# Holding back all but the first loads of an eight-core transformer kernel until the early weights have landed

### What does this kernel compute?

```python
x = x + _L0_attn_ref(_layernorm(x, axis=-1), ...)        # 8 heads, two value halves combined with lambda
x = x + _L0_xattn_ref(_layernorm(x, axis=-1), ctx_1024, ...)  # 3 rounds of slot attention with a GRU cell
x = x + _L0_ffn_ref(_layernorm(x, axis=-1), ...)         # 8 experts of 256, the best 2 chosen
x = x + _L1_attn_ref(_layernorm(x, axis=-1), ...)        # 8 heads that share one K and V, causal
x = x + _L1_xattn_ref(_layernorm(x, axis=-1), ctx_1024, ...)  # 16 heads, keys with strides 1, 2, 4, 8
x = x + _L1_ffn_ref(_layernorm(x, axis=-1), ...)         # 8 experts, soft gate with a threshold
```

### What was edited?

On SyncE, the tokens of the first two chains are issued, then the engine waits for the early weights and issues the rest. On ScalarE, the early weights are issued, the table load and the first exponential come next, then a wait for the early weights, and then the fused and the GRU weights are issued. The orders of the engines stay the same.

```diff
@@ sync @@
-            for k in range(NCH):
+            load_tokens(0)
+            load_tokens(1)
+            sp.wait_ge(early_loaded, 16)
+            for k in range(2, NCH):
                 load_tokens(k)
             for k in range(NCH):
                 load_context(k)
@@ scalar @@
             act.dma_start(early[:], a["early"]).then_inc(early_loaded, 16)
+            act.wait_ge(set_vec, 1)
+            f(warm[:], mhalf[:, 0:1], ACT.Exp)
+            act.wait_ge(early_loaded, 16)
             act.dma_start(fused[:, 0:sum(FUSED.values())], a["fused"]).then_inc(fused_loaded, 16)
             act.dma_start(gru[:], a["gru"]).then_inc(fused_loaded, 16)
-            act.wait_ge(set_vec, 1)
-            f(warm[:], mhalf[:, 0:1], ACT.Exp)
```

### What does the profiler show before the change?

How to read it: one execution, slowest core, us unless ns; L and a number is a source line. 1 busy time by engine, 2 the same in 40 slices (tenths; PEclk the granted TensorE clock), 3 DMA queues, 4 the chain that set the end, 5 groups by cost and what they waited for, 6 DMA issues and landing times.

```text
span 311.4 us, 5827 instructions; the slowest of 8 cores (307.0 to 311.4 us)
## 1 busy us (share of the span) xinstructions
PE 281.0 (90%) x1938; PEld 220.9 (71%) x1938; DVE 237.9 (76%) x930; ACT 194.4 (62%) x652; POOL 87.4 (28%) x120
## 2 busy tenths in 40 slices
PE   0699998899898988999999999999999998877994
PEld 0465454466896977899999997986799876545441
DVE  3865857867877777999745996975357698999985
ACT  1159998478889897586652115345779583654543
POOL 0455302465211011158342100201113123002344
PEclk9999999799999999999999999999999999999999
DMA  6993000000000000000000000000000000000001
GB/s 130 271 354 113 0 0 2 0 1 4 0 2 0 1 3 0 2 1 2 0 2 0 3 0 3 0 2 0 0 3 0 3 0 2 1 0 2 1 17 51
DMA packets 3941, 7.61 MB, mean 24 GB/s; under 512 B 447, under 2 KB 2555, under 8 KB 3784
## 3 DMA queue, kind: packets, MB, share of 16 engines
q1 hardware_dynamic: 3480, 6.15, 6.5%
q10 hardware_dynamic: 432, 1.10, 1.5%
HBM read 6.72 MB, written 0.52 MB: 23 GB/s over the span
## 4 chain that ended last, share of the span: by engine, by line
PE 66%; DVE 17%; ACT 9%; DMA 3%; issue 2%; POOL 2%; SPq 0%; DVEq 0%
PE PM L627 9%; PE PM L667 5%; PE PM L655 4%; PE PM L589 4%; PE PM L590 4%; PE PM L591 4%; PE PM L687 4%; PE PM L562 4%; DMA m_h<-in_x_dram 3%; PE PM L559 3%; PE PM L822 2%; PE PM L448 2%; ACT b_p L889 2%; PE PM L679 2%; DVE xn L1310 2%
## 5 line engine op out<-in xcount | busy, mean ns | idle before, releaser
L627 PE MATMUL PM<-wdn,m_h 128*128 128x128 f32 x256 | 31.1, 275 | 0.0
L627 PEld LDWEIGHTS PM<-wdn,m_h 128*128 128x128 f32 x256 | 30.0, 192 | 0.5 <-issue 0.5
L1030 ACT ACTIVATE b_p<-PM,b_nm 128x128 f32<-128x128 f32 x64 | 22.7, 379 | 12.2 <-DVE b_nm L1506 12.1
L1004 ACT ACTIVATE m_h<-PM 128x512 f32<-128x512 f32 x32 | 18.9, 597 | 9.6 <-PE PM L591 8.4
L1479 DVE SCALAR_TENSOR_TENSOR xc<-PM,m_w,xc 128x128 f32<-128x128 f32 x56 | 19.1, 346 | 6.0 <-PE PM L627 4.8
L1209 POOL TENSOR_TENSOR m_h<-m_h 128x512 f32<-128x512 f32 x16 | 17.8, 1124 | 16.4 <-ACT m_h L1004 16.4
L562 PEld LDWEIGHTS PM<-m_h 77*128 77x128 f32 x144 | 20.5, 191 | 1.4
L1219 POOL TENSOR_TENSOR b_p<-b_p,b_rs 128x512 f32<-128x512 f32 x8 | 8.3, 1040 | 47.0 <-DVE b_rs L1515 47.0
L562 PE MATMUL PM<-m_h 77*128 77x128 f32 x144 | 21.5, 276 | 0.0
L889 ACT ACTIVATE b_p<-PM,a_nm 128x128 f32<-128x128 f32 x64 | 18.8, 482 | 4.0 <-DVE a_nm L1346 4.0
L1506 DVE TENSOR_REDUCE b_nm<-PM 128x4 f32<-128x512 f32 x16 | 11.0, 689 | 11.1 <-PE PM L667 11.1
(11 more groups left out here) (295 smaller groups left out, 875.3 us busy)
## 6 DMA issues: line engine op xcount, KB each, us to landing
staging<-in_L_ffn_w_up_dram SPq DMA_DIRECT2D x2, 512.0 KB
wdn<-in_L_ffn_w_down_dram SPq DMA_DIRECT2D x1, 1024.0 KB
m_h<-in_x_dram SPq DMA_DIRECT2D x4, 128.0 KB, 9.4
staging<-in_L_attn_Wq_dram SPq DMA_DIRECT2D x1, 512.0 KB
wo<-in_L_attn_Wo_dram SPq DMA_DIRECT2D x1, 512.0 KB
fw<-in_L_ffn_expert_w_dram SPq DMA_DIRECT2D x1, 512.0 KB
out_dram<-xc SPq DMA_DIRECT2D x4, 128.0 KB, 1.7
b_p<-in_fused_dram ACTq DMA_DIRECT2D x1, 448.0 KB, 7.9
```

The lines of the kernel that those rows point to most:

```text
L627: last = mm(ch.PB[:, f, (e % 4) * 128:(e % 4) * 128 + 128], ch.m_h[:, 2 * e + k, b * T:b * T + T], wdn[:, 2 * e + k, :], start=(k == 0), s ...
L1004: f(ch.m_hj[:, j, :], ch.PB[:, j % 2, :], ACT.Relu).then_inc(B["relu_r"].sem, 1)
L1030: last = f(ch.b_p[:, j, :], ch.PB[:, h, i * T:i * T + T], ACT.Exp, bias=ch.b_nm[:, j:j + 1], accum_out=ch.b_sum[:, j:j + 1])
```

### What were the times without the change?

| | |
|---|---|
| median of 3 runs | 314.14 us (312.65 to 314.67) |
| span of the profiled execution, slowest core | 311.4 us (cores 307.0 to 311.4) |
| TensorE busy | 281.0 us, 90% of the span |
| VectorE, ScalarE, GpSimd busy | 237.9, 194.4, 87.4 us |
| DMA, GB/s in the first five of 40 slices (7.8 us each) | 130, 271, 354, 113, 0 |
| issue of early, fused, GRU weights on ScalarE | 0.74, 1.18, 1.65 us |
| issue of tokens; of context; of late weights on SyncE | from 0.74; from 2.90; from 8.20 to 14.94 us |
| first TensorE work | 10.2 us |
| first use of late weights (line 1142) | 30.8 us, no idle time before it |

### Faster or slower?

The kernel now needs 0.59% more time.

| | before | after |
|---|---|---|
| median of 13 runs | 314.39 us | 315.68 us |
| ratio, with its 95% interval | | 1.0059 (1.0035 to 1.0083) |
| spans of the eight cores in the profiled execution | 307.0 to 311.4 us | 307.8 to 313.8 us |
| VectorE starts `b_p<-early` (the step behind the GRU load), over the cores | 8.66 to 12.08 us, mean 10.43 | 9.76 to 12.73 us, mean 11.45 |
| from there to the second group of score matmuls (the first group of six 64x512 matmuls) | 9.73 to 9.98 us | 9.73 us on four cores, 11.50 to 11.79 us on the other four |

What follows compares the result with a forecast made beforehand. The prediction took the kernel's start as bound by its loads; the 2 us sooner early weights are lost waiting for GRU, which shifts everything by +1 us: 314.1 + 1 = about 315 us, predicted 315.0, range 312.5 to 317.5 us.

Steps and rivals of the forecast that it cites:

- second gate: VectorE's fused-weight step and TensorE's fourth step wait for the GRU load, predicted to land near 13 us, against 12.05.
- early start: Chain a and TensorE's first three steps begin sooner, as the early weights land at about 5.8 us, 2 us sooner.
- the first one: The wait for the early weights at the kernel's start, landing at 7.9 us before, predicted at about 5.8 us.
- 1.4 MB in 7 us: Bytes to move from 5.8 us until GRU is complete: roughly 2 us of latency and 5 us at 267 GB/s.
- the same +1 us: Everything behind the GRU load's wait shifts by about +1 us, taking 314.1 to about 315 us.
- slow start: Part of the early weights' 7.2 us stays: the first 5 us moved only 83 GB/s, DMA engines 66% busy.
- the other side: Contention explains all: early weights land near 4 us, GRU near 10.5 us, both waits end 1.5 us sooner, 312.5 us total.
- The half us that the forecast took off the early start: At the start ScalarE issues two loads ahead of its lambda exponential, costing some 0.5 us.
- The late weights: Their loads end some 1.5 us later, near 27 us, still ahead of their use at 30.8 us.

### Why the forecast held, and what it left out

The forecast was 315.0 us, one us more than before, and the kernel took 315.68 us. Its mechanism, a later GRU load at the second gate, was right and had about the forecast size. That the whole came out so near is in part luck: two effects of TensorE's clock that the forecast left out, one at the start and one near the end, worked against each other.

**Main cause: the GRU weights are issued about 4 us later and land later than the early start can use.** VectorE's `b_p` step and TensorE's first matmuls with `b_p` wait for the fused and GRU weights; the forecast said that this second gate would take back what the first one gives, and that was right. Before the change GRU landed 0.0 to 0.5 us ahead of the `b_p` step on each core, and only two of eight cores waited for it; after the change all eight did, for 1.39 to 2.21 us. Over the eight cores the landing of the early weights moved from 6.2 to 4.9 us on average (forecast: 5.8 us; 5.3 us on the slowest core), and the `b_p` step from 10.43 to 11.45 us, latest 12.73 us (forecast: about 13). On the slowest core 1.4 MB moved from 5.3 to 12.7 us, at 185 GB/s; the forecast had 1.4 MB in 7 us.

With only the hold on ScalarE (fused and GRU weights wait for the early weights, SyncE issues everything at once; the table load and the first exponential stay ahead of them) the kernel took 320.65 us and `b_p` started at 13.49 us on average: GRU was then issued behind all tokens and nearly all of the context, just ahead of the late weights. With only the hold on SyncE (tokens of the last two chains, context and late weights wait for the early weights, fused and GRU weights go out at once) it took 314.33 us, level with 314.76 us for the kernel before, and `b_p` started at 10.42 us. So the loss hangs on ScalarE's hold, and SyncE's hold, worth nothing by itself, takes back about 5 us of it. Where `b_p` starts sets where the bulk of the work begins: on all eight cores before, the way from it to the second group of score matmuls (the first six in a row of 64x512) takes 9.73 to 9.98 us.

**What the forecast left out: TensorE's clock.** It took everything behind the gate as moved by the same +1 us. After the change TensorE starts sooner (7.83 us on the slowest core, 10.20 us before) but runs dry: up to 2.06 us idle until GRU has landed. On four of eight cores the low clock then lasted longer: the first four score matmuls took 3.20 to 3.21 us, and the way from `b_p` to the second group 11.50 to 11.79 us. Averaged over the cores this adds 0.83 us (10.70 against 9.87 us) to the gate's 1.02 us; in a second execution of the same kernel it was one core of eight, and 0.22 us. With the same loads and two matmuls in the idle stretch whose result is overwritten, all eight cores took 9.73 or 9.74 us. The mean span over all cores and runs on one chip was 310.05 us before, 311.42 us changed and 310.77 us changed with the stretch filled, so of 1.4 us the idle stretch is about half and the later gate the other half. Over the six profiled executions of this study, 16 cores idled 1.4 us or more ahead of the `b_p` matmuls, and 10 of them showed the late rise; of the other 32 cores none did. What decides among the 16 is open. The Trainium skill, "TensorE: Matmul & The Clock Gate", section "What's actually happening", states that the low clock is the default and that activity releases it; the durations agree, 1.06 us against 0.59 us for the same pair of matmuls.

**The slow start was read from one core, and the cores differ.** The forecast took the core on which the early weights needed 7.2 us, held part of that for a slow start that stays, and kept for the other side the reading that it was contention altogether. The runs lie between. A part stays: in each of the six executions the quickest core needed 3.6 to 3.9 us, whatever was held back. The rest was contention, and not on every core: with the fused and GRU loads issued right behind the early weights, 8 of 16 cores needed 5.6 to 7.4 us (kernel before, and only SyncE's loads held); with these two held, none of 32 needed over 5.4 us, even with SyncE's loads let go (3.8 to 5.2 us). So what made the early weights late were above all the fused and GRU loads of the same queue. The Trainium skill, "DMA: Bandwidth & Descriptors", section "Queues, rings and completion order", states that an engine takes the descriptors of a ring in their order; by that order alone loads behind the early weights should not delay them, and the measurement says that they do. By what path is not shown. The half us that the forecast took off the early start, for ScalarE's two issues ahead of its lambda exponential, was at most 0.3 us: from the first tokens to the first TensorE work it is 2.76 or 2.77 us on seven cores after the change (2.75 to 2.77 us before) and 3.03 us on the slowest.

**Why 2 us on four cores are only 1.3 us in the median.** The metric is the slowest of eight cores, and a second loss sits at the other end. Behind the start of the second score group a core needs about 288.3 us with a mean clock of 0.999, 289.3 us with 0.993, 290.8 us with 0.987 and 293.0 us with 0.978. For the cores at 0.978 the difference arises near 280 us. Busy time in stretches after the change, core 7 (mean clock 0.978), and then core 5 (0.999); the columns are the stretch and its length, busy time of PE, PEld, DVE, ACT and POOL, granted clock, DMA share, GB/s:

```profile
274.00:280.00 6.00, 4.11 (x33) 3.05 (x31) 5.91 (x37) 3.58 (x10) 0.56 (x1) 0.92 0.01 3
280.00:286.00 6.00, 5.27 (x28) 3.86 (x27) 4.17 (x25) 1.03 (x3) 0.81 (x2) 0.50 0.00 0
286.00:292.00 6.00, 6.00 (x17) 3.71 (x17) 3.25 (x19) 1.74 (x6) 1.87 (x3) 0.50 0.01 1
```

```profile
274.00:280.00 6.00, 4.10 (x40) 2.92 (x40) 5.87 (x36) 3.34 (x10) 0.69 (x1) 1.00 0.01 3
280.00:286.00 6.00, 5.07 (x31) 3.49 (x31) 5.77 (x35) 2.46 (x9) 1.38 (x2) 1.00 0.00 0
286.00:292.00 6.00, 5.62 (x23) 2.69 (x23) 5.86 (x31) 3.01 (x12) 2.37 (x4) 1.00 0.01 1
```

Both cores worked 4.1 of 6 us from 274 to 280 us; one fell to the level of 0.50 (1.2 GHz) for over 12 us, the other stayed at 2.4 GHz. In the 29 runs of the kernel before on one chip the slowest core had a mean clock below 0.985, the mark of that long fall, 22 times; in 10 runs of the changed kernel on the same chip never, in 12 others twice. So after the change the slowest core of a run is mostly one without the long fall, before it one that fell. That the slowest core after the change is one that started late is what both profiled executions show (cores 1 and 2); the other runs have no trace. The mean over all cores and runs, which does not pick the worst, rose by 1.4 us, the slowest core's median by 1.0 us there. It also fits that filling the stretch gained 0.6 us in the mean and only 0.2 us in the median (315.52 against 315.72 us): in 7 of 11 runs of that kernel the slowest core had the fall at the end. That the late starters are spared the long fall because they reach this part later is likely, but was not tested.

**The late weights** kept out of the way, as forecast: ScalarE's first use of them, at 33.5 us, has no idle time before it.

### What carries over to other kernels?

When a first load is given the way, look for the second load that the in-order lists wait for: starting sooner is worth nothing if the next gate is held back with the rest, and the two waits now stand one behind the other. An early start that runs dry can cost more than the wait itself, as TensorE's clock may rise later; judge a start by when the bulk of the work begins, not by the first instruction. Where the metric is the slowest of several cores, read all cores of a profile, since one core's landing times differed by over 3 us from another's in the same execution.

### What did the runs show of the hardware?

- In one execution the same load, the early weights, took 3.9 to 7.4 us from issue to landing on different cores with identical programs; in the four executions with the later loads of the same queue held back the spread was 0.9 to 1.6 us.
- The granted clock in the stretches reads 1.00 from 10 to 22 us while a pair of matmuls took 1.06 us that later took 0.59 us. The kept records of the clock begin with the rise to 2.4 GHz, and a stretch without a record is shown as 1.00: on the four late cores after the change the first record begins at 21.9 to 22.8 us, on the other four at 12.8 to 15.7 us. At the start of a program the durations or the first record tell the level, not that column. Near 280 us both agree: four 128x128 matmuls took 1.22 us at 0.50 and 0.71 us at 1.00.
- The same two-level clock costs 4.7 us (293.0 less 288.3) on a core with the long fall near the end, and about 2 us, in some executions 3 us, where it rises late at the start (11.5 to 13.0 us to the second score group in place of 9.73).
